# Order and PSUM banks of the receptance's mixtures in a fused attention and channel-mix kernel

**Trace summary.** How to read it: one execution, slowest core, us unless ns; L and a number is a source line. 1 busy time by engine, 2 the same in 40 slices (tenths; PEclk the granted TensorE clock), 3 DMA queues, 4 the chain that set the end, 5 groups by cost and what they waited for, 6 DMA issues and landing times.

```text
span 1392.6 us, 28127 instructions
## 1 busy us (share of the span) xinstructions
PE 1353.0 (97%) x9484; PEld 993.8 (71%) x9484; DVE 1038.6 (75%) x1938; ACT 779.7 (56%) x1457; POOL 596.5 (43%) x797
## 2 busy tenths in 40 slices
PE   5999999999999999999999999999999999999998
PEld 4766676777767677677777767677776777767677
DVE  6767778686776868778686876868777786877764
ACT  6654736457374655737466374655637465473633
POOL 5523435253443534435253443525345353443434
PEclk9899999999999999999999999999999999999999
DMA  9421111212021121101212111121102212111011
GB/s 299 140 76 46 40 37 60 67 53 67 19 72 45 53 75 53 50 25 64 64 53 75 34 49 45 60 67 53 58 22 66 57 53 75 53 43 32 31 47 39
DMA packets 99179, 84.07 MB, mean 60 GB/s; under 512 B 49488, under 2 KB 64336, under 8 KB 99152
## 3 DMA queue, kind: packets, MB, share of 16 engines
q1 hardware_dynamic: 99152, 83.72, 19.8%
HBM read 57.75 MB, written 20.71 MB: 56 GB/s over the span
## 4 chain that ended last, share of the span: by engine, by line
PE 81%; ACT 7%; DVE 7%; issue 2%; DMA 1%; SPq 1%; ACTq 0%; DVEq 0%
PE g_bank L1264 46%; PE g_bank L1424 7%; PE o_bank L1371 7%; PE s_bank L1345 4%; PE d_bank L1377 4%; ACT s_bank L712 3%; PE s_bank L1321 3%; ACT pq L711 3%; PE s_bank L1355 2%; PE d_bank L1270 2%; DVE buf L905 2%; PE o_bank L1270 1%; DVE o_bank L1049 1%; DVE d_bank L1049 1%; PE s_bank L1270 1%
## 5 line engine op out<-in xcount | busy, mean ns | idle before, releaser
L982 DVE TENSOR_TENSOR pq<-s_bank,pq 128x512 f16<-128x512 f32 x320 | 220.2, 689 | 70.0 <-ACT s_bank L712 69.5
L978 DVE TENSOR_REDUCE mm<-s_bank 128x3 f32<-128x462 f32 (+1 forms) x384 | 198.7, 577 | 94.2 <-PE s_bank L1321 94.2
L711 ACT ACTIVATE pq<-s_bank 128x512 f16<-128x512 f32 x320 | 192.3, 601 | 93.1 <-PE s_bank L1349 92.9
L1264 PE MATMUL g_bank<-xnT,WqT 128*128 128x512 f32 x756 | 198.4, 409 | 0.0
L712 ACT ACTIVATE s_bank<-s_bank 128x512 f32<-128x512 f32 x320 | 194.7, 608 | 0.0
L1424 PE MATMUL g_bank<-buf,WkT 128*128 128x512 f32 x720 | 188.7, 408 | 5.6 <-DVE buf L905 4.2
L1264 PE MATMUL g_bank<-WoT,buf 128*128 128x512 f32 x768 | 193.5, 401 | 0.0
L1264 PE MATMUL g_bank<-WrT,buf 128*128 128x512 f32 x744 | 184.1, 396 | 0.0
L511 POOL TENSOR_TENSOR buf<-place,buf 128x512 fp32r<-128x512 f32 x64 | 82.7, 1293 | 235.0 <-ACT buf L617 235.0
L1264 PE MATMUL g_bank<-WvT,buf 128*128 128x512 f32 x708 | 174.5, 395 | 0.0
L1264 PEld LDWEIGHTS g_bank<-WrT,buf 128*128 128x128 f32 x744 | 137.3, 188 | 39.5 <-issue 10.8
(11 more groups left out here) (166 smaller groups left out, 2122.8 us busy)
## 6 DMA issues: line engine op xcount, KB each, us to landing
xa<-in_x SPq DMA_DIRECT2D x64, 256.0 KB, 3.5
x<-in_x SPq DMA_DIRECT2D x64, 256.0 KB, 2.8
out<-x SPq DMA_DIRECT2D x48, 256.0 KB, 2.0
place<-x SPq DMA_DIRECT2D x16, 256.0 KB, 2.4
out<-place SPq DMA_DIRECT2D x16, 256.0 KB, 2.0
k_all<-k_scratch SPq DMA_DIRECT2D x15, 256.0 KB, 2.9
k_low<-k_scratch SPq DMA_DIRECT2D x15, 256.0 KB, 3.0
v_main<-v_scratch SPq DMA_DIRECT2D x15, 256.0 KB, 2.8
```

What stands on the lines that cost most here:

```text
L711: nc.scalar.activation(pq[:, n, HI, :], bank[:, :], ACT.Exp, scale=SCALE).then_inc(p_hi, 1)
L978: nc.vector.reduce_max(maxima, scores, AX.X).then_inc(reduced, 1)
L982: nc.vector.tensor_tensor(pq[:, n, LO, :], score_bank[5 * g + n][:, :], pq[:, n, HI, :], ALU.subtract).then_inc(p_lo, 1)
L1264: ins = nc.tensor.matmul(dst, stationary(s, c), moving(m, c), start=(c, n) == (0, 0), stop=(c, n) == (chunks - 1, len(PRODUCTS) - 1))
```

**Starting point.**

| | before |
|---|---|
| median of 3 runs | 1393.03 us (1392.62 to 1393.97) |
| profiled execution, its own time | 1394.31 us |
| its span in the profile | 1392.6 us |
| granted TensorE clock, mean | 0.994 |
| TensorE busy (PE) | 1353.0 us, 97% |
| VectorE busy (DVE) | 1038.6 us, 75% |
| ScalarE busy (ACT) | 779.7 us, 56% |
| GpSimd busy (POOL) | 596.5 us, 43% |
| chain that ended last | PE 81%, ACT 7%, DVE 7%, issue 2% |

**Computes.**

```python
def xattn(query, context, Wq, Wk, Wv, Wo):
    Q, K, V = heads(query @ Wq.T), heads(context @ Wk.T), heads(context @ Wv.T)
    attn = softmax(einsum('bqhd,bkhd->bhqk', Q, K) / sqrt(32))
    return merge(einsum('bhqk,bkhd->bqhd', attn, V)) @ Wo.T

def ffn(x, W_r, W_k, W_v, mu_r, mu_k):
    x_prev = concatenate([zeros, x[:, :-1, :]], axis=1)
    xr = mu_r * x + (1.0 - mu_r) * x_prev
    xk = mu_k * x + (1.0 - mu_k) * x_prev
    r = sigmoid(einsum('btc,dc->btd', xr, W_r))
    k = einsum('btc,dc->btd', xk, W_k)
    return r * einsum('btc,dc->btd', square(relu(k)), W_v)

x = x + tanh(g_xattn[0]) * xattn(layernorm(x), ctx_1024, Wq, Wk, Wv, Wo)
x = x + tanh(g_ffn[0]) * ffn(layernorm(x), W_r, W_k, W_v, mu_r, mu_k)
```

**Modification.** The receptance's mixtures are made in the order of chunks 0, 1, 3, 2. The second, chunk 1, goes to `g_bank[1]` instead of `d_bank`, as soon as the relu of the second k product has been read out of that bank, and so ahead of the low part of chunk 0; the fourth k product, which writes `g_bank[1]`, waits for the low part of chunk 1. Chunk 3 is mixed in `d_bank` after the low part of chunk 0, and chunk 2 in `o_bank` after `mT_copy`. On ScalarE the upper part of chunk 1 and the first of k2 stand ahead of `mT_copy`, and the upper parts of chunks 3 and 2 behind it, both ahead of the first exponentials; before, that of chunk 3 stood between the second and the third tile of exponentials. On VectorE the low part of chunk 2 takes the place behind the first low part of the probabilities. `XR_COUNT` gives each chunk its place in the order.

```diff
--- before.py
+++ after.py
@@ -193,7 +193,9 @@
         mT_bank = o_bank
 
         xk_bank = [(o_bank, d_bank)[c % 2] for c in range(C)]
-        xr_bank = [d_bank, d_bank, o_bank, d_bank]
+
+        xr_bank = [d_bank, g_bank[1], o_bank, d_bank]
+        XR_COUNT = (1, 2, 4, 3)
 
         K_BANK = R_BANK = V_BANK = WO_BANK = [g_bank[n] for n in (0, 1, 0, 1)]
 
@@ -736,15 +738,13 @@
                     nc.scalar.activation(dst[:, 0:2, :], src[:, 0:2, :], ACT.Copy).then_inc(x2_half, 1)
                     nc.scalar.activation(dst[:, 2:4, :], src[:, 2:4, :], ACT.Copy).then_inc(x2_ready, 1)
 
-            def mix_high(i, dst, c, src, mixed_ready, hi_ready):
-                act.wait_ge(mixed_ready, i * C + c + 1)
-                high(dst[:, HI, c, :], src[c][:, :], hi_ready)
-
             def xr_high(i, c):
-                mix_high(i, buf2, c, xr_bank, xr_mixed, xr_hi)
+                act.wait_ge(xr_mixed, i * C + XR_COUNT[c])
+                high(buf2[:, HI, c, :], xr_bank[c][:, :], xr_hi)
 
             def xk_high(i, c):
-                mix_high(i, buf3, c, xk_bank, xk_mixed, xk_hi)
+                act.wait_ge(xk_mixed, i * C + c + 1)
+                high(buf3[:, HI, c, :], xk_bank[c][:, :], xk_hi)
 
             def mT_copy(i):
                 act.wait_ge(mT_done, i + 1)
@@ -774,15 +774,15 @@
                     k_relu(i - 1, 0)
                     k_relu(i - 1, 1)
                     xr_high(i - 1, 0)
-                mT_copy(i)
-                if ffn:
                     k2_high(i - 1, 0)
                     xr_high(i - 1, 1)
+                mT_copy(i)
+                if ffn:
+                    xr_high(i - 1, 3)
                     xr_high(i - 1, 2)
                 exps(i, 0, 0)
                 exps(i, 0, 1)
                 if ffn:
-                    xr_high(i - 1, 3)
                     k2_high(i - 1, 1)
                 exps(i, 0, 2)
                 exps(i, 0, 3)
@@ -1048,25 +1048,28 @@
                     dve.wait_ge(xk_lo, i * C + c - 1)
                 nc.vector.scalar_tensor_tensor(xk_bank[c][:, :], diff[:, c, :], mu[:, 1, c:c + 1], x2[:, c, 0:N], ALU.mult, ALU.add).then_inc(xk_mixed, 1)
 
-            def mix_r(i, c, queries=True):
+            def mix_r(i, c):
 
                 if c == 0:
                     dve.wait_ge(xk_lo, (i + 1) * C)
-                elif c != 2:
-                    dve.wait_ge(xr_lo, i * C + (c + 1) // 2)
-                elif queries:
+                elif c == 1:
+                    dve.wait_ge(relu_ready[0], 2 * i + 2)
+                elif c == 2:
                     dve.wait_ge(mT_ready, i + 2)
+                else:
+                    dve.wait_ge(xr_lo, i * C + 1)
                 nc.vector.scalar_tensor_tensor(xr_bank[c][:, :], diff[:, c, :], mu[:, 0, c:c + 1], x2[:, c, 0:N], ALU.mult, ALU.add).then_inc(xr_mixed, 1)
 
-            def mix_low(i, dst, c, src, hi_ready, lo_ready):
-                dve.wait_ge(hi_ready, i * C + c + 1)
-                low(dst[:, LO, c, :], src[c][:, :], dst[:, HI, c, :], lo_ready)
-
             def xr_low(i, c):
-                mix_low(i, buf2, c, xr_bank, xr_hi, xr_lo)
+                dve.wait_ge(xr_hi, i * C + XR_COUNT[c])
+                if c == 3:
+
+                    dve.wait_ge(xr_mixed, i * C + XR_COUNT[2])
+                low(buf2[:, LO, c, :], xr_bank[c][:, :], buf2[:, HI, c, :], xr_lo)
 
             def xk_low(i, c):
-                mix_low(i, buf3, c, xk_bank, xk_hi, xk_lo)
+                dve.wait_ge(xk_hi, i * C + c + 1)
+                low(buf3[:, LO, c, :], xk_bank[c][:, :], buf3[:, HI, c, :], xk_lo)
 
             for t in range(TT):
                 xT_low(0, t)
@@ -1098,16 +1101,16 @@
                     kv_low_part(G + 1)
                     weight_low(units(5)[3:])
                 if ffn:
+                    mix_r(i - 1, 1)
                     xr_low(i - 1, 0)
-                    mix_r(i - 1, 1)
+                    mix_r(i - 1, 3)
                     mix_r(i - 1, 2)
                     xr_low(i - 1, 1)
-                    mix_r(i - 1, 3)
-                    xr_low(i - 1, 2)
+                    xr_low(i - 1, 3)
                     k_relu(i - 1, 2)
                 p_low(i, 0, 0)
                 if ffn:
-                    xr_low(i - 1, 3)
+                    xr_low(i - 1, 2)
                 p_low(i, 0, 1)
                 p_low(i, 0, 2)
                 p_low(i, 0, 3)
@@ -1413,6 +1416,9 @@
                     pe.wait_ge(q_copied, (i + 1) * G + 4)
                 else:
                     wait_relu(pe, i, columns[0] - 2)
+                    if columns == (3,):
+
+                        pe.wait_ge(xr_lo, i * C + XR_COUNT[1])
                 for e in range(C):
                     if before:
                         before(e)
@@ -1433,7 +1439,7 @@
                 else:
                     pe.wait_ge(u_ready, i * TT + t)
                 product(R_BANK[t][:, :], lambda s, c: buf2[:, s, c, cols(t)], lambda m, c: WrT[:, m, c, :], C,
-                        (lambda c: pe.wait_ge(xr_lo, i * C + c + 1)) if t == 0 else None).then_inc(r_done, 1)
+                        (lambda c: pe.wait_ge(xr_lo, i * C + max(XR_COUNT[:c + 1]))) if t == 0 else None).then_inc(r_done, 1)
 
             def ffn_v(i, t, beside=None):
```

More of the change, by code:

```diff
@@ L776, in step @@
                     xr_high(i - 1, 0)
+                    k2_high(i - 1, 0)
+                    xr_high(i - 1, 1)
                 mT_copy(i)
                 if ffn:
-                    k2_high(i - 1, 0)
-                    xr_high(i - 1, 1)
+                    xr_high(i - 1, 3)
                     xr_high(i - 1, 2)
```

**Effect.** Slower: a run takes 0.78% more time than it did.

| | before | after |
|---|---|---|
| median | 1393.50 us (4 runs) | 1404.39 us (4 runs, 1403.58 to 1406.26) |
| span in the profile | 1392.6 us | 1402.9 us |
| TensorE busy | 1353.0 us | 1349.8 us |
| VectorE busy | 1038.6 us | 1051.9 us |
| granted TensorE clock | 0.994 | 0.995 |

The changed kernel is slower: ratio 1.0078, 95% interval 1.0066 to 1.0090, or 10.9 us between the medians and 10.3 us between the two profiled spans. TensorE's own work and its clock did not grow. VectorE runs the same 1938 instructions and is busy 13.3 us longer.

The account below looks back on a forecast made before the run. The prediction took TensorE (97% busy) to bound the kernel, so only its waits could be won. A gain of 15 x (0.48 - 0.05) = 6.5 us gave 1386.5 us, range 1384.5 to 1390.

Parts of the forecast that it names:

- The step that failed: VectorE ahead of the fourth k product: five operations end at about 634.05, TensorE begins at 634.06; 0.05 us lost.
- the k2 copies come earlier and lie off the path: ScalarE's copies of k2: moved earlier, they were said to lie off the path; no cost was given.
- The sum: Over 15 runs of the step: 0.48 us won less 0.05 us lost each, 6.5 us in all.
- The gain: Ahead of the values' first product: the 0.48 us wait for VectorE's last low part of the probabilities goes.
- The 0.25 us that were said to be left before TensorE asks: Values' first product: the last low part of the probabilities ends near 640.55, with 0.25 us to spare.
- The way named as the strongest to no gain: Fourth k product: VectorE's longer run and the maxima's copy delay it 0.5 us or more a step, 1394 us.

**Why the prediction was wrong.**

**The main cause.** The forecast was 1386.5 us, faster; the change gave 1404.39 us, slower by a ratio of 1.0078. The cause is that two of VectorE's mixtures (L1061 of the kernel after, which read two tensors in SBUF) were held by GpSimd's instructions on k2 (the squared relu of a k product), which ScalarE's moved copy had released earlier. The step that failed is the one that put a mixture, a low part (the mixture less its rounded copy), two mixtures and a low part on VectorE ahead of the fourth k product, at 0.66 to 0.72 us apiece, with 0.05 us lost at that product. Two of these mixtures took 1.30 and 1.53 us where 0.75 is usual, and TensorE waited 1.25 us a step at that product, 18.8 us in 15 steps.

The change had moved ScalarE's copy of the first k2 ahead of the copy of the turned maxima. The copy releases GpSimd's low part of k2, and the square of the second k2 follows it; the two now ran just when VectorE came to its third and fourth mixtures, and each mixture ended 0.55 us behind the GpSimd instruction inside which it had started. With that one copy put back behind, and everything else as changed, the kernel took 1386.67 us against 1394.06 before; with GpSimd's low part held until the mixtures were written, and the copy left early, 1387.02 us. With only the square held, so that the third mixture still met the low part, it took 1393.06 us.

The Trainium skill, "SBUF — State Buffer", section "Who interferes with whom", states the rule: "A DVE instruction with two SBUF inputs contends with a GpSimd instruction that reads SBUF". Its section "Summary: rules for kernel authors" says that of such a pair the second one to issue fully blocks until the first finishes. The trace agrees, both ways round: the mixture started inside GpSimd's instruction was stretched from 0.75 to 1.30 and 1.53 us, and, with the copy put back, the GpSimd low part that was released while a mixture ran was stretched from 1.29 to 1.48 us. The first of the two sections also says that a VectorE instruction with at most one SBUF input, outside the 2-port perf modes, keeps clear of GpSimd. The trace agrees here too: VectorE's low part that reads a PSUM bank and SBUF took 0.69 us, its usual time, with GpSimd's instruction over 0.52 us of it (634.84 to 635.53, against 635.01). No run made a mixture with one of its tensors in PSUM. That the two inputs in SBUF are the reason therefore rests on this comparison and on the page.

**The statement that the k2 copies come earlier and lie off the path was wrong in its use.** They are off the path by their own results, for no product was waiting for them. But the copy sets when GpSimd starts, and GpSimd's instructions held up VectorE's mixtures. The sum asked only what each instruction waits for by semaphore.

**The gain was right, with less to spare than was said.** The forecast said that the wait of 0.48 us ahead of the values' first product goes, by moving one copy of a mixture ahead of the exponentials. In the changed kernel that wait went from 9.2 us in 18 times to 2.1 us in 3, but there the fourth k product was late by 1.35 us and ScalarE's first exponential by 1.00 us, both against the score matmuls; as an estimate, the 0.35 us between them would by itself have taken most of the wait away. The clean test is the kernel with ScalarE's k2 copy put back: the fourth k product began 0.33 us after the last score matmuls, against 0.32 before, and the wait was 3.0 us in 4 times. 15 x (0.48 - 0.05) = 6.5 us was forecast, and that kernel gained 7.4 us (1394.06 - 1386.67; interval of the ratio 0.9936 to 0.9969). The 0.25 us that were said to be left before TensorE asks left out the time from the end of the last low part of the probabilities to the product's start, 0.25 us before (641.05 to 641.30). With the copy put back the low part ended at 637.03, TensorE was free at 637.23 and the product began at 637.27, with nothing to spare.

**The way named as the strongest to no gain was the right place with another cause and too small.** It spoke of the fourth k product held by VectorE's longer run and by the maxima's copy behind another copy, with 0.5 us or more a step and 1394 us. The hold was there, but 1.25 us, and the maxima's copy had no part in it: in one step it was ready at 636.05, ahead of the mixture that waits for it, at 636.77.

**The signs were in the trace of the kernel before.** These rows of that trace lie just where the change acts (L507 is GpSimd's low part of k2, L503 its square, L1059 a mixture):

```profile
632.14 0.63 ACT L617 ACTIVATE buf<-place 128x512 fp32r<-128x512 f32 x1
...
632.84 1.34 POOL L507 TENSOR_TENSOR buf<-place,buf 128x512 fp32r<-128x512 f32 x1 [2.19 <-ACT buf L617]
...
634.01 0.76 DVE L1059 SCALAR_TENSOR_TENSOR d_bank<-place,mu,x 128x512 f32<-128x512 f32 x1
...
634.15 1.51 POOL L503 TENSOR_TENSOR place<-place 128x512 f32<-128x512 f32 x1
```

GpSimd's square took 1.51 us beside a mixture, and the later squares of the step 1.04 us. So GpSimd was already being held by a mixture. The first k2 low part began at 632.84, when the third mixture (632.28 to 633.04) was nearly over. It was released by the copy at 632.14 that the change moved up by about 1.4 us against the score matmuls, so that GpSimd's instructions came first and two mixtures behind them.

**A miss in the experiments.** The copy moved up alone, in the kernel before, was expected to cost 2 to 10 us and cost 1.5 us (ratio 1.0011, interval 1.0002 to 1.0021), though one mixture a step took 1.47 us. The price of a slow mixture depends on who waits for it. By the trace, 0.5 us of idle ScalarE time ahead of the first exponential took up most of the delay there; in the changed kernel the fourth k product waits for a low part that stands behind both mixtures, and one slow mixture a step cost 6.4 us (1393.06 - 1386.67).

**What to carry to other kernels.**

When a change moves an instruction that releases GpSimd, lay GpSimd's next instructions on the timeline beside VectorE's, and look for VectorE instructions with two SBUF tensors: here whichever came second waited, with no semaphore and no idle time to show it. A duration that differs between copies of one instruction (1.51 against 1.04 us here) can mark an overlap of this kind that exists already. If the order on the other engine can't be kept, one wait that holds GpSimd until the VectorE instructions on the path are through can be enough; here it turned 1404.4 us into 1387.0.

**What the runs showed of the hardware.**

A VectorE mixture of 128x512 with both tensors in SBUF that started inside a GpSimd instruction ended 0.55 to 0.57 us after it, in all 30 cases of the changed kernel, though alone it takes 0.75 us from its start; the time that it is held counts as busy, not idle. In the kernel before, a mixture that started 0.17 us before GpSimd's low part ended (634.01, against 634.18) took its usual 0.76 us. GpSimd's low part, held by a mixture, took 1.48 us with the k2 copy put back, and 1.78 us in the kernel before with that copy moved up, in place of 1.29, and its square 1.50 in place of 1.04. The two engines took turns: in the changed kernel GpSimd's square started at 636.25, just before the low part ahead of it ended and with a mixture waiting since 635.56. The mixture went first and ended at 636.86, and the square, 0.46 us longer than alone, ended at 637.75.
